# A static order of stages: ready stages ranked by the longest way to the end instead of by due times

**Profiler page.** The page is one execution under the profiler, slowest core; times in us unless marked ns, Lnnn a source line. Parts: engine busy times, 40 slices in busy tenths (PEclk is TensorE's granted clock), DMA queues, the critical chain, the costliest instruction groups (busy, mean ns, idle before and its releaser), DMA issues. The chain is left out here.

```text
span 2366.2 us, 30315 instructions
## 1 busy us (share of the span) xinstructions
PE 1920.3 (81%) x11064; PEld 685.2 (29%) x11064; DVE 1672.1 (71%) x2829; ACT 1442.3 (61%) x1619; POOL 538.9 (23%) x402
## 2 busy tenths in 40 slices
PE   2466768867889988998899888998899889888787
PEld 1013213323233322332233322332233323322212
DVE  4896887588967798759966897859875764263251
ACT  3884585667457774687567765787467445555313
POOL 0000004502440244104320234014310342252000
PEclk7667779978999989999999999999999999999869
DMA  6743242054214440234215430424112302310200
GB/s 211 270 140 107 82 147 84 19 187 116 72 36 126 135 128 28 77 125 129 81 34 159 125 107 28 135 90 151 37 62 72 85 27 72 86 27 19 67 23 10
DMA packets 144564, 219.75 MB, mean 93 GB/s; under 512 B 9696, under 2 KB 85984, under 8 KB 144416
## 3 DMA queue, kind: packets, MB, share of 16 engines
q1 hardware_dynamic: 143264, 213.62, 29.3%
q10 hardware_dynamic: 1152, 4.19, 0.5%
HBM read 177.61 MB, written 40.11 MB: 92 GB/s over the span
## 5 line engine op out<-in xcount | busy, mean ns | idle before, releaser
L1022 DVE SCALAR_TENSOR_TENSOR ring<-ring,kap,edges 128x1024 f32<-128x1024 f32 x512 | 688.1, 1381 | 193.3 <-ACT ring L844 190.1
L932 ACT ACTIVATE pair<-psX 128x1024 f32<-128x1024 f32 x512 | 508.6, 1019 | 345.3 <-PE psX L1398 341.2
L844 ACT ACTIVATE ring<-rho,nkap,wj 128x1024 f32<-128x1024 f32 x512 | 606.4, 1231 | 163.8 <-PE psG L1348 75.4
L787 POOL TENSOR_SCALAR pair<-pair 128x1024 f32<-128x1024 f32 x256 | 318.4, 1250 | 558.9 <-ACT pair L932 558.5
L1396 PE MATMUL psX<-qs,ks 96*128 96x512 f16 (+1 forms) x1024 | 399.6, 390 | 51.5 <-ACT pair L932 14.5
L1398 PE MATMUL psX<-absent,identb 128*128 128x512 fp8e4 x1024 | 396.1, 387 | 0.0
L1287 PE MATMUL psG<-ring,vp 128*17 128x512 f32 x2048 | 297.0, 702 | 121.8 <-DVE ring L1022 120.5
L1211 DVE CUSTOM_DVE_ANT_0 psX<-psX,absrow 128x1024 f32<-128x1024 f32 x256 | 311.4, 1234 | 93.6 <-PE psX L1378 93.6
L1431 PE MATMUL psU<-pair,vals 128*32 128x512 f32 x2048 | 282.4, 614 | 2.9 <-DVE chunk L1228 2.9
L801 POOL TENSOR_TENSOR xb<-xb,bo 128x1024 f32<-128x1024 f32 x16 | 38.5, 2409 | 840.7 <-DMA xb<-xs_d 840.7
L795 POOL TENSOR_TENSOR U<-U,chunk 128x512 f32<-128x512 f32 x112 | 161.3, 1440 | 286.7 <-DVE chunk L1228 286.6
(11 more groups left out here) (129 smaller groups left out, 1730.9 us busy)
## 6 DMA issues: line engine op xcount, KB each, us to landing
edges<-edge_d SPq DMA_DIRECT2D x128, 512.0 KB, 4.0
rho<-rows_d SPq DMA_DIRECT2D x64, 512.0 KB, 5.5
absrow<-absent_d SPq DMA_DIRECT2D x64, 256.0 KB, 2.7
xb<-xs_d SPq DMA_DIRECT2D x32, 512.0 KB, 4.1
parts_d<-hilo SPq DMA_DIRECT2D x32, 512.0 KB, 4.3
xs_d<-xb SPq DMA_DIRECT2D x24, 512.0 KB, 3.4
qs<-parts_d SPq DMA_DIRECT2D x48, 256.0 KB, 3.9
ks<-parts_d SPq DMA_DIRECT2D x48, 256.0 KB, 4.1
```

The lines of the kernel that those rows point to most:

```text
L787: nc.gpsimd.tensor_scalar(tile, tile, math.exp(CLIP), math.exp(-CLIP), ALU.min, ALU.max).then_inc(s_clip, 1)
L844: nc.scalar.activation(g_buf(stage), rho_buf(("rho", b, h)), ACT.Relu, bias=nkap[:, b % 2, h:h + 1], scale=wj[:, b % 2, jt, h:h + 1]).then ...
L932: nc.scalar.activation(pair[:, 2 * (m % 2) + p, :], slot(use), ACT.Exp).then_inc(free_sem(use), 1)
L1022: nc.vector.scalar_tensor_tensor(tile, tile, kap[:, b % 2, h:h + 1], edges[:, e % EDGES, :], ALU.add, ALU.mult).then_inc(s_mul, 1)
```

**Starting point.**

| quantity | before |
|---|---|
| time, median of 3 runs | 2358.82 us (2358.65 to 2367.84) |
| profiled execution, time and span | 2368.14 us, 2366.2 us |
| PE busy | 1920.3 us (81%) |
| DVE busy | 1672.1 us (71%) |
| ACT busy | 1442.3 us (61%) |
| POOL busy | 538.9 us (23%) |
| DMA queue 1 | 29.3% of 16 engines |
| mean granted TensorE clock | 0.914 |

**Reference program.**

```python
x = _layernorm(x + _L0_gnn_ref(x, adj, adj[None], ...))   # GAT, 8 heads: softmax(leaky_relu(e_i + e_j) + beta*log(prior)) @ xW, then W_out
x = _layernorm(x + _L1_gnn_ref(x, adj, W, a))             # GAT, 1 head: relu(softmax(leaky_relu(e_i + e_j)) @ h)
x = _layernorm(x + _L2_gnn_ref(x, adj, Wq, bq, ...))      # 4 heads, clipped scores, a softmax in each chunk of 128 keys, inner norm
x = _layernorm(x + _L3_gnn_ref(x, adj, wq, bq, ...))      # 4 heads, masked attention with the row maximum, out projection
```

**Patch.** No stage, instruction, buffer or semaphore rule is altered. The sequence in which each engine runs its stages, and which half of `psX` a stage gets, come out of the plan anew:

- the rank of a ready stage is the length of the longest chain of stages that follows it, in the plan's own durations (`WORK`, `LANDING`), data and buffer dependencies alike, and no longer its due time;
- a stage that fills a half is only ready when everything its reader waits for, other than what follows from the stage itself, is done (`held_up_by`);
- score stages of one unit follow those of the unit before, and the maxima passes of one head follow one another.

```diff
         for p in range(2):
             use(t + p, ("sc", layer, b, i, p), ("ex", layer, b, i, p), ("stack", layer, b, 0), ("stack", layer, b, 1),
-                when(layer == 3, "mrd", b))
+                when(layer == 3, "mrd", b), when(i, "sc", layer, b, i - 1, p))
...
-                use(t, ("mx", b, it, h), ("mxr", b, it, h), ("stack", 3, b, 0), ("stack", 3, b, 1))
+                use(t, ("mx", b, it, h), ("mxr", b, it, h), ("stack", 3, b, 0), ("stack", 3, b, 1),
+                    when(it, "mx", b, it - 1, h))
...
-    return in_turn(due, after, uses)
+    for stage, freed_by in uses.items():
+        after[stage] += [s for s in held_up_by(stage, freed_by, due, after) if s not in after[stage]]
+    return in_turn(longest_first(after), after, uses)
+
+
+def longest_first(after):
+
+    engine_of = {name: engine for engine, names in WORK.items() for name in names}
+    missing, way = dict.fromkeys(after, 0), dict.fromkeys(after, 0.0)
+    for inputs in after.values():
+        for s in inputs:
+            missing[s] += 1
+    ends = [s for s, count in missing.items() if not count]
+    while ends:
+        stage = ends.pop()
+        name = stage[0]
+        way[stage] -= WORK[engine_of[name]][name] + LANDING.get(name, SIGNAL)
+        for s in after[stage]:
+            way[s] = min(way[s], way[stage])
+            missing[s] -= 1
+            if not missing[s]:
+                ends.append(s)
+    return way
+
+
+def held_up_by(stage, freed_by, due, after):
+
+    known = {stage: True}
+
+    def follows(s):
+        if s not in known:
+            known[s] = False
+            if due[stage] <= due[s] < due[stage] + 60.0:
+                known[s] = any([follows(q) for q in after[s]])
+        return known[s]
+
+    found, chain = [], [freed_by]
+    while chain:
+        for q in after[chain.pop()]:
+            if q != stage:
+                (chain if follows(q) else found).append(q)
+    return list(dict.fromkeys(found))
```

**Effect.** The edit cost 2.3% of the run time.

The changed kernel takes 2419.35 us (median; 2409.94 to 2421.89) against 2361.39 us for the kernel before in the same comparison: ratio 1.0234, interval 1.0198 to 1.0270. It is slower by 2.3%, about 58 us.

The account below looks back on a forecast made before the run. The prediction took TensorE to pace the middle of the program, with gains at the two ends: 2359 - 35 (tail) - 25 (fill) - 10 (middle) = about 2290 us, range 2215 to 2355.

Parts of the forecast that it names:

- "Little" in mid-program: Middle of the program: TensorE paces it, at most 28 us in 230 to win; 10 us gain taken.
- The tail, -35 us: End of the program: last batch's norm, projections and maxima go ahead, older units fill gaps; about 35 us less.
- The fill, -25 us: From 230 to 690 us: layer 0 goes first, next layers start sooner, TensorE 81% busy, not 76%; about 25 us less.
- The rival: From 690 to 2070 us: TensorE's share falls from 89% to 84%, costing about 80 us; about 2400 us; slower 0.14.

Follow-up runs that it names:

- run 113: Not a run label: in "they run 113 us ahead of the last score", "run" is a verb and 113 us a time.

**Why the prediction was wrong: the rank costs some 80 us and starves short stages that share the PSUM halves.**

The main cause of the 2.3% loss is the new rank. With it replaced by the due times again and all else of the change kept (a half of `psX` filled only when its reader can take it, scores and maxima passes in a fixed order), the kernel took 2340.13 us, 1.0% less than before; the whole change took 2419.35 us, 2.3% more. So the rank costs some 80 us, and the rest of the change gains some 24. One kind of stage with a low rank accounts for much of it: with only the 16 stages ranked first that transpose layer 1's sums, the changed kernel took 2362.60 us, 57 us less, the time of before (ratio 0.9995, 0.9980 to 1.0010).

Where the time goes, read from the traces of one batch in mid-program (first layer 2 score of batch 3 to that of batch 4; us). "At the lower clock" is the part of the busy time at the lower of the two granted levels:

| kernel | batch | TensorE busy | idle | busy at the lower clock | 32 maxima passes spread over |
|---|---|---|---|---|---|
| before | 260.3 | 228.0 | 32.3 | 12.9 | 120 |
| the whole change | 276.5 | 241.6 | 34.9 | 35.2 | 73 |
| layer 1's transposes ranked first | 266.0 | 239.4 | 26.6 | 34.3 | 76 |
| maxima passes ranked first | 280.6 | 246.0 | 34.6 | 47.6 | 41 |
| due times, rest of the change kept | 265.7 | 234.1 | 31.6 | 26.1 | 128 |

Every row has 1384 to 1386 matmuls, and weighted by the granted clock the busy time is 221 to 224 us in each. So 13.6 of the 16.2 us that the whole change loses per batch are matmuls at the lower clock, and only 2.6 us are idle time. Why the rank brings the lower clock is not shown. The maxima passes that it presses together go with it in the first four rows, but the last row, one of the slower batches of its kernel, has more time at the lower clock than before with the passes spread wider.

How short stages are held back, read from the trace after. The longest way counts a chain of stages and does not count that the stages share engines and two PSUM halves. Layer 2's 16 units of a batch form such a chain, and each of their 32 scores ranks a little above the second of the next batch's two layer 1 transposes (445 to 486 against 440). This one starts 110 us after its input, 1 us after the last score; the first, which ranks 485, starts 8 us after its input. Behind the second hangs the next batch's own layer 2, so a circle closes, here from batch 3's transposes to batch 4's:

| step after | us |
|---|---|
| transposes at 994.5 to the end of the norm at 1016.8 | 22.3 |
| to layer 2's input transposes at 1057.4, again behind scores | 40.6 |
| to the first score at 1117.1 (projections, transfers through HBM) | 59.7 |
| 16 units, to the end of the last score at 1273.1 | 156.0 |
| to the next transposes at 1274.2 | 1.1 |
| sum | 279.7 |

The third step is not all transfers: the last of them lands at 1088.6 us, and the first score, low in rank itself, starts 28.5 us later, behind layer 3's units and other layers' projections. Before, the second step was 5 us, and the first score then waited only for the older units to end: the same circle took 261.2 us (969.8 to 1231.0). With the transposes ranked first, they run 113 us ahead of the last score. The circle is not cut by that; it closes over the next short stage, layer 2's input transposes, which start 1 us after the last score (987.4 to 1253.5 us, 266.1). In it, the way from the last score of batch 3 to the first of batch 4 is as long as after (121.1 and 120.5 us), and the 16 units between are shorter (145 instead of 156 us). So that the transposes' rank costs 57 us is shown; the way by which it does is shown only in part. In the profiled executions, which lie 47 us apart, 20 us are gained by the first layer 2 score of batch 4 and the other 27 by that of batch 7. The 22 us between that kernel and the one with due times also stay open.

The steps of the prediction:

- *"Little" in mid-program.* This is the step that failed most: the middle was taken as paced by TensorE and so as indifferent to order (-10 us), but 49 us were lost from batch 1 to batch 5, and one batch went from 260.3 to 276.5 us. TensorE's busy share of the stretch from 690 to 2070 us hardly moved (88.7% before, 88.2% after). A busy share of nearly 90% did not mean that the order was free: with more of the matmuls at the lower granted clock, 6948 of them fill the stretch as 7378 did. During layer 2's units the mean granted clock fell from 0.96 to 0.89, and over the whole kernel a score matmul took 412 ns instead of 390.
- *The tail, -35 us.* It was predicted that the last batch's projections and maxima would go ahead of the older batch's units. The projections did move up: their input transposes started 17 us after the norm instead of 41. The maxima did not: the 32 passes ran alone behind the units (42.7 us at a clock of 0.51, before 42.5 us at 0.50). What the projections won was lost again, as the norm ended 34 us after the last layer 2 instead of 25, and projections and transfers took 35 us instead of 23. So the way from the last layer 2 to the first pass shrank by 2 us only, and the whole tail by 9. The plan's ranks show why the maxima stayed behind: the older batch's scores rank from 101 down to 76, the projections 83 and 80, the first maxima pass 67. From the first pass to the last the rank counts 17 us; on VectorE, which they share, the 32 passes take 38.7. The due times were blamed for an order of the maxima that the rank keeps.
- *The fill, -25 us.* It was predicted that layer 0 would go first between 230 and 690 us and that the next layers would then start sooner. Layer 0 did go first (ScalarE ran 160 of its passes there instead of 133), and batch 1's layer 2 began later, at 560.4 us instead of 527.7: 33 us lost instead of 25 won. A gain in the fill came only without the rank: with due times and the rest of the change, it began at 485.3 us.
- *The rival.* It named the right side, and its 2400 us lies 19 us under the time, but by luck. It looked for the loss in TensorE's busy share falling to 84%, which stayed at 88%. It blamed the holding back of scores until their readers are free, but the rule that does this made the kernel 1.6% faster with due times. And it counted 35 us won in the tail, where 9 came.

On the clock in the last batch's block of maxima passes: TensorE's weight loads waited there 32.8 us for VectorE's passes, and the trace shows the lower of its two levels, 1.2 GHz (granted 0.50 and 0.51). The Trainium skill says on the page "TensorE: Matmul & The Clock Gate", section "What's actually happening", that the throttled state is the default and activity releases it; these two stretches agree.

**What to carry to other kernels.**

A rank by the longest way counts latency and no capacity: 32 passes of one engine count as the few that hang on each other, and a short stage that shares a buffer with a long run of slightly higher ranked ones waits for the whole run. Look in the trace for such a stage by the time from its last input to its start, and follow what hangs on it around to the next batch. When it is moved up, look which stage takes its place. Compare how many matmuls a stretch holds, and at which granted clock, and not only its busy share. Take a change of several parts apart: here one part gained 1.6% and another lost 3.4%.

A plan that makes the order can also be asked for its own end. Played with the durations in the kernel, it ends at 2189 us before, at 2228 with the whole change and at 2126 with the due times back in it: the sign of each was there before any run.

**What the runs showed of the hardware.**

GpSimd's 402 instructions took 538.9 us before, 603.5 us after and 617.0 us with the transposes ranked first, though that kernel is as fast as before. The same addition of 128x512 took 1.27 or 2.25 us by what VectorE did at the time. GpSimd and VectorE in the trace after (start, duration):

```profile
1190.06 2.25 POOL L837 TENSOR_TENSOR U<-U,chunk 128x512 f32<-128x512 f32 x1
1195.26 1.27 POOL L837 TENSOR_TENSOR U<-U,chunk 128x512 f32<-128x512 f32 x1
```

```profile
1189.71 1.45 DVE L1064 SCALAR_TENSOR_TENSOR ring<-ring,kap,edges 128x1024 f32<-128x1024 f32 x1
1195.30 2.32 DVE L1064 SCALAR_TENSOR_TENSOR ring<-ring,kap,edges 128x1024 f32<-128x1024 f32 x1 [0.30 <-ACT ring L886]
```

Of the two, the one that began second was stretched by about 1 us: GpSimd's addition from 1.27 to 2.25 us, VectorE's instruction to 2.32 us, from the 1.28 us that is its median where no GpSimd instruction runs beside it. (The 1.45 us in the first pair overlap the end of an earlier GpSimd instruction.) Over the whole trace after, the addition's median is 1.27 us alone (48 times), 1.28 us where it began before VectorE's (12) and 2.24 us where VectorE's began first (52). The Trainium skill, page "GPSIMD Engine Reference", section "Specifications", says that GpSimd's SBUF interfaces are shared with VectorE and contend with VectorE instructions that have two SBUF inputs. These pairs agree: VectorE's instruction here reads `ring` and `edges`, both in SBUF.
